# One table product per tile in the binning of edges, and message sums over 64-row halves

## The chip, the core and the metric

The kernel runs on one core of a Trainium2 chip. Its time is the device time of one execution in microseconds (us). The engines are TensorE (PE, with its weight loads PEld), VectorE (DVE), ScalarE (ACT), GpSimd (POOL) and SyncE (SP, which here only issues transfers).

## The reference

One graph layer over N = 100,000 nodes with 160 features and E = 25,000 edges (200 tiles of 125 edges):

```python
h = jnp.maximum(_layernorm(x, axis=-1), 0.0)
s, v = h[:, :64], h[:, 64:].reshape(N, 32, 3)
skip_s, skip_v = s @ W_skip0, einsum('nmi,mk->nki', v, W_skip1)
s, v = s @ W_nl0, einsum('nmi,mk->nki', v, W_nl1)
w = relu(edge_feature @ W_fc1) @ W_fc2
xs, xv = s[dst], v[dst]                       # gather per edge
tp = concatenate([...products of w, xs, xv and the edge's direction...])
agg = jax.ops.segment_sum(tp, src, num_segments=N) / 32.0
out_s = agg[:, :96] @ W_out_s + skip_s        # and the same for v
x = x + concatenate([silu(out_s[:, :64]), sigmoid(out_s[:, 64:])[:, :, None] * out_v])
```

The sources of the edges are uniform over the nodes, so 128 nodes have about 32 edges.

## The kernel before, in words

The core runs three stages, one after the other.

**Binning** (200 tiles of 125 edges) finds for every group of nodes the list of its edges. There are 392 bins of 256 nodes, with 128 slots each. For tile t, DVE writes the one-hot `bin_hot` (125 edges x 392 bins, `bins_of`, line 647). TensorE keeps running counts in two PSUM tiles `p_cnt` by three products per tile: `tri_rest` of this tile, `ones_bf` of this tile into the other buffer's turn, `tri_before` of a later tile (`count`, line 1042). DVE multiplies `bin_hot` with the counts and sums (line 659), which gives each edge its `rank` in its bin. Then a one-hot over the 128 slots is built from the rank twice: once scaled by the tile's number (`slot_t`, on ACT in two steps, `off_slot` line 899 and `slot_t` line 892) and once by the edge's row in the tile (`slot_r`, on POOL, line 496). Two products (`table`, line 1049) add them into `p_tile` and `p_row`. DVE combines the two into the table `slots_i` (line 671), which raises `b_fin`; TensorE and the rest of the edge stage wait for it. The tiles are in a ring of 8 (`BR`); the first 8 and the last 8 are written out, the others are in a loop.

**Edges** (50 groups of 4 tiles) computes the message of each edge and stores it in a table in HBM. Its code is not changed.

**Nodes** (98 macros of 1,024 nodes, 4 bins each) works in a software pipeline over the macros. POOL fetches the messages of macro i+2 with four indirect DMAs of 128 rows (`fetch`, line 529), then raises the variances of i+2 to the power -0.5 (`ln_n`, line 535, output `n_rstd`). DVE, in the order of its program, does `gate(i-1, 1)` (764, 765), `shift_n` (628, `n_bias`), `norm_last` (802), `residual` (772), `stats_n(i+2)` (610, then small sums 613 to 624), three one-hots `hot` of 128 slots x 256 nodes (752) between the small sums, `gate(i, 0)`. ACT normalizes (958), copies transposed features (965, 966), makes the sigmoids (985) and the fourth one-hot in two steps (`distances` 972, `last_hot` 979). TensorE transposes (1176, 1177), multiplies by the skip weights (1184, 1188) and adds the messages by products with the one-hots (`add`, 1199). Every engine runs its own list in order; the semaphores between them set who waits.

## Time and profile before

| | |
|---|---|
| three runs, us | 1364.35, 1365.98, 1367.78 (median 1365.98) |
| profiled execution, us | 1356.92, span of the core 1355.0 |
| busy share | PE 94%, PEld 84%, DVE 89%, ACT 79%, POOL 80% |
| mean granted TensorE clock | 0.984 of full speed |
| binning | from 23.8 to 193.9 us of the span (200 tiles) |
| edges | to about 600 us |
| nodes | to 1355 us (98 macros) |

The shares are means over three stages. In each stage it matters which wait ends last, so the stages are read apart.

### The profile page before, as it was taken

Reading aid. Unit: us, or ns where it says so; the run is one execution under the profiler, and the core shown is the slowest. Engines: PE = TensorE matmul, PEld = TensorE weight load, DVE = VectorE, ACT = ScalarE, POOL = GpSimd, SP = SyncE. Lnnn points to the kernel's source line nnn. Section 1 sums busy time; section 2 is a strip of 40 time slices with the busy share of each in tenths; the row PEclk is TensorE's granted clock in tenths of the full one; section 3 lists DMA queues with packets and bytes.
Section 4 is the critical chain, followed back from the end, with each engine's and each line's share of the span. In section 5 each row is a group of like instructions: output and inputs, shape, how many; then the busy total and the mean of one; then the engine's idle time right before and its main releaser. Section 6 shows DMA issues by size and latency. Waiting matters only on the chain.

```text
span 1355.0 us, 35147 instructions
## 1 busy us (share of the span) xinstructions
PE 1271.0 (94%) x9057; PEld 1142.1 (84%) x9057; DVE 1207.4 (89%) x4348; ACT 1071.5 (79%) x2574; POOL 1080.8 (80%) x1054
## 2 busy tenths in 40 slices
PE   3999979999999999977999999999999999999997
PEld 2777758888888888867899999999999999998996
DVE  6999988888889888856899999999999999999996
ACT  3999977888888888846788788878888888787785
POOL 6999988888878778417788888888888888888883
PEclk9999998999999999988999999999999999999999
DMA  3000003444434444325787887878777787878774
GB/s 109 1 0 0 0 23 83 109 111 113 108 104 118 109 113 108 91 71 140 215 241 227 231 230 230 239 225 240 227 233 228 232 231 233 238 229 234 227 233 128
DMA packets 90918, 212.25 MB, mean 157 GB/s; under 512 B 15030, under 2 KB 56281, under 8 KB 90878
## 3 DMA queue, kind: packets, MB, share of 16 engines
q1 hardware_dynamic: 62462, 155.23, 37.1%
q0 software_dynamic: 28416, 56.56, 17.6%
q8 instruction: 16, 0.26, 0.1%
q14 instruction: 24, 0.20, 0.0%
HBM read 127.73 MB, written 84.00 MB: 156 GB/s over the span
## 4 chain that ended last, share of the span: by engine, by line
PE 50%; POOL 18%; issue 13%; DMA 8%; ACT 5%; DVE 3%; ACTq 0%; POOLq 0%; SPq 0%; DVEq 0%
POOL mg L529 17%; PE bank L1042 7%; DMA mg<-messages,slot_m 7%; PE bank L1105 5%; PE bank L1049 5%; PE bank L1199 5%; PE bank L1184 4%; PE bank L1158 4%; PE bank L1134 3%; PE bank L1122 3%; PE bank L1089 3%; PE bank L1118 2%; PE bank L1120 2%; ACT nn L958 2%; PE bank L1176 2%
## 5 line engine op out<-in xcount | busy, mean ns | idle before, releaser
L529 POOL DMA_INDIRECT mg<-messages,slot_m x392 | 444.8, 1135 | 121.4 <-issue 110.2
L958 ACT ACTIVATE nn<-xb,n_bias,n_rstd 128x160 f32<-128x160 f32 x588 | 300.6, 655 | 22.3 <-DVE n_bias L628 21.4
L1199 PE MATMUL bank<-mg,hot 128*128 128x192 f32 x1568 | 299.2, 334 | 11.6 <-DVE hot L752 11.6
L1184 PE MATMUL bank<-wsk_a,nt_a 128*128 128x160 f32 x1568 | 294.8, 311 | 4.0 <-DVE ob L765 3.0
L1199 PEld LDWEIGHTS bank<-mg,hot 128*128 128x128 f32 x1568 | 251.7, 191 | 11.8 <-DVE hot L752 11.8
L480 POOL DMA_INDIRECT xg<-x,dst_g x200 | 207.4, 1037 | 61.9 <-issue 56.6
L1184 PEld LDWEIGHTS bank<-wsk_a,nt_a 128*128 128x128 f32 x1568 | 226.4, 192 | 13.2 <-issue 9.0
L610 DVE BATCH_NORM_STATS2 n_stat<-xb 128x6 f32<-128x160 f32 x784 | 186.6, 310 | 4.0 <-DMA xb<-x 3.8
L535 POOL TENSOR_TENSOR n_rstd<-n_sum,neg_half 128x8 f32<-128x8 f32 x98 | 163.7, 1671 | 15.4 <-DVE n_sum L624 13.4
L496 POOL TENSOR_SCALAR slot_r<-iota_slot,rank,row_no 125x128 bf16<-125x128 f16 x200 | 160.0, 804 | 6.1 <-DVE rank L659 0.5
L1176 PE MATMUL bank<-ident,nn 128*128 128x128 f32 x784 | 136.0, 296 | 26.1 <-ACT nn L958 21.9
L1176 PEld LDWEIGHTS bank<-ident,nn 128*128 128x128 f32 x784 | 113.3, 207 | 50.1 <-ACT nn L958 43.7
L965 ACT ACTIVATE nt_a<-bank 128x512 f32<-128x512 f32 x196 | 115.7, 590 | 40.7 <-PE bank L1177 38.7
L772 DVE TENSOR_TENSOR ob<-ob,xb 128x1280 f32<-128x1280 f32 x98 | 145.5, 1484 | 0.1
L1188 PE MATMUL bank<-wsk_z,nt_z 128*128 128x64 f32 x784 | 130.1, 248 | 0.0
L1188 PEld LDWEIGHTS bank<-wsk_z,nt_z 128*128 128x128 f32 x784 | 128.5, 191 | 0.0
L882 ACT ACTIVATE hn<-xg,e_bias,e_rstd 125x160 f32<-125x160 f32 x200 | 108.9, 653 | 17.9 <-DVE e_bias L628 17.9
L659 DVE CUSTOM_DVE_ANT_0 rank_junk<-bin_hot,bank 125x392 bf16<-125x392 bf16 x200 | 112.3, 561 | 4.6 <-PE bank L1042 1.4
L918 ACT ACTIVATE tpt<-bank 128x375 f32<-128x375 f32 x200 | 99.5, 497 | 13.1 <-PE bank L1105 11.8
L985 ACT ACTIVATE sg<-bank 128x384 f32<-128x384 f32 x196 | 94.2, 481 | 18.8 <-PE bank L1199 17.3
L752 DVE TENSOR_SCALAR hot<-iota_local,mg 128x256 f32<-128x256 f32 x294 | 93.8, 348 | 16.6 <-DMA mg<-messages,slot_m 16.4
L972 ACT ACTIVATE off<-iota_local,mg 128x256 f32<-128x256 f32 x98 | 49.7, 507 | 74.1 <-DMA mg<-messages,slot_m 74.0
(147 smaller groups left out, 2976.7 us busy)
## 6 DMA issues: line engine op xcount, KB each, us to landing
xb<-x SPq DMA_DIRECT2D x97, 640.0 KB, 6.0
out_dram<-ob SPq DMA_DIRECT2D x97, 640.0 KB, 3.6
messages<-msg SPq DMA_DIRECT2D x50, 390.6 KB
mg<-messages,slot_m POOLq DMA_INDIRECT x392, 5.2
ef<-edge_feat_t SPq DMA_DIRECT2D x50, 125.0 KB, 6.0
xg<-x,dst_g POOLq DMA_INDIRECT x200
xb<-x SPq DMA_DIRECT2D x1, 420.0 KB
out_dram<-ob SPq DMA_DIRECT2D x1, 420.0 KB
```

What stands on the lines that cost most here:

```text
L480: pool.indirect_dma_start(xg[:, b, t, :], None, x[:, :], bass.IndirectOffsetOnAxis(ap=dst_g[:, b, t:t + 1], axis=0)).then_inc(e_x[b], 16)
L496: pool.tensor_scalar(slot_r[:, k % GE, :], iota_slot[0:ET, :], rank[:, k:k + 1], row_no[:, 0:1], ALU.is_equal, ALU.mult).then_inc(b_row, 1)
L529: pool.indirect_dma_start(mg[:, u, k, :], None, messages[:, :], bass.IndirectOffsetOnAxis(ap=slot_m[:, u, k:k + 1], axis=0)).then_inc(n.g[ ...
L535: pool.tensor_tensor(n_rstd[:, u, :], n_sum[:, u, 4, :], neg_half[:, :], ALU.pow).then_inc(n.pw, 1)
L610: last = dve.bn_stats(stat[:, t, :], rows[:, t, :])
L772: dve.tensor_tensor(ob[:, u, :, :], ob[:, u, :, :], xb[:, u, :, :], ALU.add).then_inc(n.res, 1)
L958: last = act.activation(nn[:, u % 2, h, :, g % 4], xb[:, u, g, :], ACT.Relu, bias=n_bias[:, u, g:g + 1], scale=n_rstd[:, u, g:g + 1])
L965: act.activation(nt_a[:, h, :], q_t[h], ACT.Relu)
L1176: pe.transpose(q_t[h][:, t * P:(t + 1) * P], nn[:, u % 2, h, 0:P, t], ident[:])
L1184: pe.matmul(z[:, t, 0:F], nt_a[:, h, t * P:(t + 1) * P], wsk_a[:], start=(t % 2 == 0), stop=False, skip_group_check=True)
L1188: pe.matmul(z[:, 2 * j:2 * j + 2, F:Z], nt_z[:, h, :], wsk_z[:, 2 * V * j:2 * V * j + 2 * V], start=False, stop=every, skip_group_check=True)
L1199: last = pe.matmul(q_z[h][:, t, 0:Z], hot[:, u % 2, g // 2, (g % 2) * P:(g % 2) * P + P], mg[:, u, g // 2, 0:Z], start=False, stop=True, s ...
```

## The change

Two parts of the program are rewritten.

In binning, `slot_t`, `slot_r` and their two products become one one-hot `slot_v` and one product per tile, with values that hold the row within a block of 10 tiles. The block is found otherwise: after each block, DVE adds to `empty` where the table is still zero, by one more operation per 10 tiles on the PSUM table. Each bin now counts two groups of 128 nodes at once: `bin_hot` carries the weight 16 for one and 2 to the power -12 for the other, and POOL splits the sum, 5 tiles at a time, by seven small operations, into `slot` (0 to 63 or 64 to 127), which ACT waits for (`b_dec`). The ring is 20 tiles, and the table product runs 10 tiles behind the counts. Constants and the statistics of the first two edge groups stand in another place. The code after the last tile is longer.

In the nodes, a slot list has 64 slots for 128 nodes, so a one-hot is 128 x 128; DVE makes all four and ACT none. A message sum is a product over 64 rows, in the order t = 0, 2, 1, 3, so that neighbours use different halves of the rows.

```diff
-        bin_hot = sb("bin_hot", [ET, BR, NB], BF16)
+        bin_hot = sb("bin_hot", [ET, BR, NB], F16)
...
-                def tile_b(t, k):
-                    wait(pool, b_tab, t - GE + 1)
-                    pool.wait_ge(b_rank, t + 1)
-                    pool.sem_inc(s_held, 1)
-                    pool.tensor_scalar(slot_r[:, k % GE, :], iota_slot[0:ET, :], rank[:, k:k + 1], row_no[:, 0:1],
-                                       ALU.is_equal, ALU.mult).then_inc(b_row, 1)
+                def tile_b(t, k, q):
+                    if k % BATCH == BATCH - 1:
+                        pool.wait_ge(b_rank, t + 1)
+                        pool.tensor_tensor(both[:, b, :], ranks, unit[:, tiles], ALU.mult).then_inc(b_split, 1)
+                        pool.tensor_tensor(share[:, b, :], ranks, unit_odd[:, tiles], ALU.mult).then_inc(b_share, 1)
...
+                        pool.tensor_tensor(slot[:, first:k + 1], evens[:, b, :], share[:, b, :], ALU.add).then_inc(b_dec, 1)
...
-                    dve.tensor_scalar(bin_hot[:, k, :], iota_bin[0:ET, :], bin_of[:, bass.ds(t, 1)], None,
-                                      ALU.is_equal).then_inc(b_hot, 1)
+                    dve.tensor_scalar(bin_hot[:, k, :], iota_bin[0:ET, :], bin_of[:, bass.ds(t, 1)],
+                                      weight[:, bass.ds(t, 1)], ALU.is_equal, ALU.mult).then_inc(b_hot, 1)
...
-                stats_e(0, 0)
-                stats_e(1, 1)
-                shift_e(0, 0)
...
+                def tile_b(t, k, q):
+                    if k % BLOCK == 3 and not (isinstance(t, int) and t < BR):
+                        dve.wait_ge(b_tab, t - 13)
+                        dve.scalar_tensor_tensor(out=empty[:, r, :], in0=p_tab[r], scalar=0.0, in1=empty[:, r, :],
+                                                 op0=ALU.is_equal, op1=ALU.add).then_inc(b_empty, 1)
...
+                    if isinstance(t, int) and t == BATCH:
+                        stats_e(0, 0)
+                    if isinstance(t, int) and t == BLOCK + BATCH:
+                        stats_e(1, 1)
+                    if isinstance(t, int) and t == BR - 1:
+                        shift_e(0, 0)
...
-                    wait(act, b_tab, t - GE + 1)
-                    wait(act, b_off, t)
-                    act.wait_ge(b_rank, t + 1)
-                    act.activation(off_slot[:, k % GE, :], iota_slot[0:ET, :], ACT.Abs, bias=rank[:, k:k + 1],
+                def tile_b(t, k, q):
+                    act.wait_ge(b_dec, BR // BATCH * q + k // BATCH + 1)
+                    act.activation(off_slot[:, k % 2, :], iota_slot[0:ET, :], ACT.Abs, bias=slot[:, k:k + 1],
                                    scale=-1.0).then_inc(b_off, 1)
-                    if tile_exists(t - 1):
-                        slots_of(t - 1, (k - 1) % BR)
+                    wait(act, b_tab, t - BLOCK + 1)
+                    act.wait_ge(b_off, t + 1)
+                    r = k % BLOCK
+                    act.activation(slot_v[:, r, :], off_slot[:, k % 2, :], ACT.Relu, bias=row_no[:, r:r + 1],
+                                   scale=neg_row[:, r:r + 1]).then_inc(b_slot, 1)
...
-                    for o, slot in ((p_tile, slot_t), (p_row, slot_r)):
-                        last = pe.matmul(o, slot[:, k % GE, :], bin_hot[:, k, :], start=False, stop=False,
-                                         skip_group_check=True)
-                    last.then_inc(b_tab, 1)
+                    pe.matmul(p_tab[k // BLOCK % 2], slot_v[:, k % BLOCK, :], bin_hot[:, k, :], start=False, stop=False,
+                              skip_group_check=True).then_inc(b_tab, 1)
...
-                    if tile_exists(t - 2):
-                        table(t - 2, (k - 2) % BR)
+                    if tile_exists(t - BLOCK):
+                        table(t - BLOCK, (k - BLOCK) % BR, q if k >= BLOCK else q - 1)
...
-                        for t in range(4):
-                            g = 4 * h + t
-                            last = pe.matmul(q_z[h][:, t, 0:Z], hot[:, u % 2, g // 2, (g % 2) * P:(g % 2) * P + P],
-                                             mg[:, u, g // 2, 0:Z], start=False, stop=True, skip_group_check=True)
+                        pe.wait_ge(n.hot, i + 1)
+
+                        for t in (0, 2, 1, 3):
+                            slots = slice(CAP * (t // 2), CAP * (t // 2) + CAP)
+                            pair = 2 * h + t % 2
+                            last = pe.matmul(q_z[h][:, t, 0:Z], hot[slots, u % 2, pair, :], mg[slots, u, pair, 0:Z],
+                                             start=False, stop=True, skip_group_check=True)
```

On ACT in the binning loop, before (two tiles; `off_slot` is the distance of each slot number to the rank, the second step turns it into a one-hot):

```order
L898 REGISTER_ALU [waits b_off,b_tab]
L899 ACTIVATE off_slot<-iota_slot,rank 125x128 [waits b_rank]
L892 ISA
L892 ACTIVATE slot_t<-off_slot,tile_no,neg_tile 125x128
L293 REGISTER_ALU
```

And after, in the same place:

```order
L971 ACTIVATE off_slot<-iota_slot,slot 125x128 [waits b_dec]
L311 ISA
L974 REGISTER_ALU [waits b_tab]
L976 ACTIVATE slot_v<-off_slot,row_no,neg_row 125x128 [waits b_off]
L971 ACTIVATE off_slot<-iota_slot,slot 125x128 [waits b_dec]
```

Before, the second step stood one tile behind the first (`slots_of(t - 1)`) and did not wait for the instruction in front of it; now it takes the output of the instruction directly in front of it and waits for its end (`b_off`). The first step waits for POOL (`b_dec`) and no longer for DVE (`b_rank`).

On DVE behind the last tile, before: the first row waits for the end of all products (`b_end`), the third writes the table and raises `b_fin`, the fourth belongs to the edge stage.

```order
L659 ISA rank 125x1
L667 TENSOR_REDUCE most<-bank 125x1 [waits b_end]
L669 CAST most_i<-most 125x1 [waits b_most]
L671 SCALAR_TENSOR_TENSOR slots_i<-bank,tab_row 128x392 [waits b_rows_sb]
L844 RECIPROCAL vec_r<-vec_r 125x200 [waits s_sqrt]
```

And after (`s_dve_steps` is DVE's wait for its own instruction before):

```order
L733 TENSOR_SCALAR whole<-bank 125x392 [waits b_end]
L734 TENSOR_SCALAR whole<-whole 125x392 [waits s_dve_steps]
L735 TENSOR_REDUCE most<-whole 125x1 [waits s_dve_steps]
L736 SCALAR_TENSOR_TENSOR rest<-bank,whole 125x392
L738 TENSOR_REDUCE most<-rest 125x1 [waits s_dve_steps]
L741 SCALAR_TENSOR_TENSOR empty<-bank,empty 128x392 [waits b_rows_sb]
L741 SCALAR_TENSOR_TENSOR empty<-bank,empty 128x392
L744 TENSOR_SCALAR most<-most 125x1 [waits s_dve_steps]
L746 SCALAR_TENSOR_TENSOR tab_row<-empty,tab_row 128x392 x2
L749 TENSOR_TENSOR most<-most 125x1 [waits s_dve_steps]
L750 TENSOR_TENSOR empty<-tab_row 128x392
...
L752 TENSOR_SCALAR slots_i<-empty 128x392
```

Two operations of 392 columns stood between the end of the products and the table; now there are eleven, most of them one behind the other, and four on a single column (one is in the line of dots).

## Rows read from the trace of the kernel before

**Rows 1.** Busy time by stretch: stretch, its length, busy us (and instructions) by engine, PEclk, DMA

```profile
60.00:120.00 60.00, 60.00 (x364) 43.83 (x362) 58.66 (x218) 56.38 (x146) 58.02 (x74) 1.00 0.00 0
...
800.00:900.00 100.00, 96.67 (x675) 91.91 (x674) 94.47 (x336) 81.71 (x202) 83.44 (x68) 1.00 0.79 230
```

**Rows 2.** Timeline, one tile of binning: start us, us, engine, line, operation

```profile
101.16 0.33 PE L1042 MATMUL bank<-bin_hot,tri_before 125*125 125x392 bf16 x1
...
101.30 0.37 DVE L647 TENSOR_SCALAR bin_hot<-iota_bin,bin_of 125x392 bf16<-125x392 f16 x1
...
101.64 0.56 DVE L659 CUSTOM_DVE_ANT_0 rank_junk<-bin_hot,bank 125x392 bf16<-125x392 bf16 x1
```

**Rows 3.** Timeline, the start of binning

```profile
7.33 0.78 DVE L591 TENSOR_TENSOR vec_sq<-vec 125x600 f32<-125x600 f32 x1
...
12.48 1.01 DVE L647 TENSOR_SCALAR bin_hot<-iota_bin,bin_of 125x392 bf16<-125x392 f16 x4
...
22.02 1.00 DVE L610 BATCH_NORM_STATS2 e_stat<-xg 125x6 f32<-125x160 f32 x4 [5.29 <-DMA xg<-x,dst_g]
...
23.84 0.56 DVE L659 CUSTOM_DVE_ANT_0 rank_junk<-bin_hot,bank 125x392 bf16<-125x392 bf16 x1
...
23.95 1.95 ACT L882 ACTIVATE hn<-xg,e_bias,e_rstd 125x160 f32<-125x160 f32 x4 [14.45 <-DVE e_bias L628]
...
24.55 0.56 DVE L659 CUSTOM_DVE_ANT_0 rank_junk<-bin_hot,bank 125x392 bf16<-125x392 bf16 x1
...
25.71 0.79 ACT L899 ACTIVATE off_slot<-iota_slot,rank 125x128 f32<-125x128 f16 x2
```

**Rows 4.** Timeline, the end of binning

```profile
190.53 0.86 ACT L892 ACTIVATE slot_t<-off_slot,tile_no,neg_tile 125x128 bf16<-125x128 f32 x2
...
192.65 0.57 DVE L667 TENSOR_REDUCE most<-bank 125x1 f32<-125x392 f32 x1 [2.55 <-PE bank L1073]
...
193.32 0.56 DVE L671 SCALAR_TENSOR_TENSOR slots_i<-bank,tab_row 128x392 int32<-128x392 f32 x1
```

**Rows 5.** Timeline, one macro of the nodes, POOL and DVE

```profile
901.73 1.68 POOL L535 TENSOR_TENSOR n_rstd<-n_sum,neg_half 128x8 f32<-128x8 f32 x1
...
903.44 0.17 DVE L628 SCALAR_TENSOR_TENSOR n_bias<-n_sum,n_rstd 128x8 f32<-128x8 f32 x1
...
904.27 1.49 DVE L772 TENSOR_TENSOR ob<-ob,xb 128x1280 f32<-128x1280 f32 x1
...
904.91 1.67 POOL L529 DMA_INDIRECT mg<-messages,slot_m  x1 [0.31 <-issue]
...
908.80 0.16 DVE L624 SCALAR_TENSOR_TENSOR n_sum<-n_sum 128x8 f32<-128x8 f32 x1
...
909.11 1.68 POOL L535 TENSOR_TENSOR n_rstd<-n_sum,neg_half 128x8 f32<-128x8 f32 x1
```

**Rows 6.** Waits from 700 to 1300 us: total, times, longest

```profile
POOL mg L529 <- issue: 91.3, 324, 1.2
...
POOL n_rstd L535 <- DVE n_sum L624: 3.8, 7, 1.2
```

**Rows 7.** Timeline, TensorE: a product over 64 rows (edges), one message sum (nodes)

```profile
402.32 0.65 PE L1134 MATMUL bank<-wfc,hid 64*125 64x224 f32 x4
...
402.89 0.30 PEld L1105 LDWEIGHTS bank<-ident,tp 125*128 125x128 f32 x3 [0.28 <-issue]
...
900.33 1.28 PEld L1199 LDWEIGHTS bank<-mg,hot 128*128 128x128 f32 x8
```

**Rows 8.** Groups by line: busy us, mean ns of one, idle before

```profile
L529 POOL DMA_INDIRECT mg<-messages,slot_m x392 | 444.8, 1135 | 121.4 <-issue 110.2 <-DMA messages<-msg 11.2
...
L752 DVE TENSOR_SCALAR hot<-iota_local,mg 128x256 f32<-128x256 f32 x294 | 93.8, 348 | 16.6 <-DMA mg<-messages,slot_m 16.4
...
L647 DVE TENSOR_SCALAR bin_hot<-iota_bin,bin_of 125x392 bf16<-125x392 f16 x200 | 71.0, 356 | 0.0
...
L516 POOL TENSOR_TENSOR cr_a<-w4xv,hat 125x256 f32<-125x256 f32 x50 | 31.0, 619 | 36.3 <-DVE w4xv L684 36.3
```

More of the change, by code:

```diff
@@ new lines, in _ @@
+                dve.reduce_max(most[:, 0:1], whole[:], AX_X)
+                link(dve.scalar_tensor_tensor(out=rest[:], in0=total, scalar=1.0 / W_EVEN, in1=whole[:],
+                                              op0=ALU.mult, op1=ALU.subtract))
+                dve.reduce_max(most[:, 1:2], rest[:], AX_X)
+                dve.wait_ge(b_rows_sb, 1)
+                for r in range(2):
+                    last = dve.scalar_tensor_tensor(out=empty[:, r, :], in0=p_tab[r], scalar=0.0, in1=empty[:, r, :],
+                                                    op0=ALU.is_gt, op1=ALU.mult)
@@ new lines, in _ @@
+                link(last)
+                dve.tensor_scalar(most[:, 2:3], most[:, 1:2], SHARE, None, ALU.mult)
+                for r in range(2):
+                    last = dve.scalar_tensor_tensor(out=tab_row[:, r, :], in0=empty[:, r, :], scalar=2.0 * BLOCK * ET,
+                                                    in1=tab_row[:, r, :], op0=ALU.mult, op1=ALU.add)
+                link(last)
+                dve.tensor_tensor(most[:, 3:4], most[:, 0:1], most[:, 2:3], ALU.max)
+                link(dve.tensor_tensor(empty[:, 0, :], tab_row[:, 0, :], tab_row[:, 1, :], ALU.add))
@@ L674, in products @@
+                dve.tensor_copy(most_i[:], most[:, 3:4])
+                dve.tensor_scalar(slots_i[:], empty[:, 0, :], float(ET * NT), None, ALU.min).then_inc(b_fin, 1)
                 def products(p, c):
```

219 lines of the change are left out of this document (121 added, 98 removed).

## The prediction

> **What bounds the kernel now.** I read the busy time by stretch first, then a timeline of each stage, because three stages follow each other and the means of the page mix them. In binning [rows 1] PE is busy for all of 60 us with 364 products, which is 5 products per tile and so 72.8 tiles: 0.824 us a tile, 0.166 us a product. DVE (58.7) and POOL (58.0) look just as full, so one tile has to be read closely. `tri_before` starts at 101.16 and lasts 0.33, and the next `rank` starts at 101.64, 0.15 behind its end; `bin_hot`, which stands between two `rank`, started at 101.30, 0.34 before [rows 2]. At the start of the stage, where nothing had to be waited for, two `rank` stand only 0.71 apart with a `bin_hot` between them [rows 3]. So DVE needs 0.71 and TensorE sets 0.83. At the end of the stage [rows 4] the last one-hots of ACT end at 191.39, DVE starts its final part at 192.65 and ends it at 193.88, where the edge stage begins.
>
> The nodes are over half of the time. There PE is busy 97%, DVE 94% and ACT 82% of a stretch [rows 1], and TensorE looks like the bound. POOL shows the lowest share but one. Its timeline says otherwise: from one `n_rstd` to the next it takes 7.38 us (901.73 to 909.11) [rows 5]. In that time it has the 1.68 of `n_rstd`, four fetches of 1.135 in the mean [rows 8] and four gaps of 91.3/324 = 0.28 before them [rows 6]: 1.68 + 4.54 + 1.13 = 7.35. Of 600 us it waits for DVE's `n_sum` 3.8 [rows 6]. So POOL's own list is the bound of the nodes. One fetch takes 1.67: it starts at 904.91, while DVE's `residual` (904.27 to 905.76, two inputs from SBUF) runs. `residual` follows `n_bias` (903.44), which follows the end of `n_rstd` (903.41) [rows 5], so this meeting is tied to POOL's own cycle. DVE is the second bound: from `n_bias` to the end of `n_sum` (903.44 to 908.96) 5.52, plus 1.68 of POOL and two hand-overs of about 0.1, is 7.3.
>
> **The change, nodes.** POOL's list stays as it was: four fetches of 128 rows, one `n_rstd`. So nothing that TensorE or ACT save shortens the cycle. What they save: a message sum is 8 weight loads in 1.28, 0.16 each [rows 7]. Over 64 rows the trace has a neighbour: four products of 224 columns over 64 rows take from 402.32 to 402.89, when the next weight load begins after 0.28 of pause [rows 7], 0.57 in place of 4 x 0.187 = 0.75 (0.16 for 192 columns is 0.187 for 224). The pairs overlap, and the pause is paid once. For 8 instructions of 192 columns I get 4 x 0.16 + 0.28 = 0.92 in place of 1.28, some 0.7 per macro with both halves. The Trainium skill (TensorEngine Tiling (Array Packing), Key Properties) says that tiles work in parallel and that a change of the tiling mode drains the engine, which agrees with the overlap and the 0.28. By its factor of two alone (Theoretical Speedup) the sums would cost 1.28 less per macro. Neither is on the path. ACT loses its two steps and its wait for the fetch; it was not on the path either. DVE makes four one-hots of 128 columns for three of 256. A `hot` takes 348 ns for 256 columns of 4 bytes, `bin_hot` 356 for 392 of 2 bytes [rows 8]; both fit a fixed part of 0.22 and a rate of two or four elements per cycle of about 1 ns. Two `hot` start 0.26 apart; with 128 columns I take 0.195, so 4 x 0.195 = 0.78 for 0.79: nothing. What is left is the ramp at the start and the last macros, where TensorE and ACT are on the chain: four sums in the last macros, 0.36 each, and about 1 us at the start. Nodes: -2.5 us (from -8, if the few waits of POOL went too, to 0).
>
> **The change, binning.** TensorE: 4 products, 0.663 a tile. It stops being the bound; three others are near.
> - ACT. The second step now waits for the end of the first. Two `off_slot`, the second of which waits for the first, took 0.79 together, 0.40 each with no gap [rows 3]; two `slot_t` took 0.86, so one follows another after 0.38 [rows 4]. A tile costs 0.40 + 0.01 + 0.39 = 0.80 (0.78 at least, 0.85 if such a wait costs 0.05).
> - DVE. 0.71, plus the operation on `empty` (a 392-wide one that reads PSUM is 0.57 with its tail [rows 4], 0.48 without) each ten tiles, 0.05, plus what the second per-partition scalar of `bin_hot` costs, which no row shows (0 to 0.06), plus meetings with POOL's small operations (0 to 0.05). 0.76 to 0.87; I take 0.81, near the low end, since `bin_hot` was only 0.04 longer in the mean with POOL busy without a break.
> - The ring through DVE and TensorE: `rank` 0.56 with its sum [rows 3], 0.15 to TensorE (taken like the way back), two products 0.33, `tri_before` 0.33, 0.15 back [rows 2]: 1.52 for two tiles, 0.76.
>
> Behind ACT's new wait stands only its own next tile. But TensorE's list is in order: its `table` product waits for `slot_v` of ten tiles before, behind it stand the counts of the next tile, and DVE's `rank` waits for those. So DVE can be at most some ten tiles ahead of ACT, and the slower of the two sets the pace.
>
> Start: DVE made 21 instructions from 7.33 to 13.49 (12.48 + 1.01), 0.29 each. It then waited for gathers and their statistics until 23.84 [rows 3]. Now 34 instructions stand ahead of the first `rank`, seven of them tiny: about 16.5. The statistics (22.02 to 23.84, 1.8 each) lie between tiles. The path of ACT: `rank` of tile 4 at 21.1 (1 us of that for the slower clock at the start), POOL's seven small operations 1.8 (estimated at 0.25 each; 0.62 for 256 columns [rows 8] is the upper end, nothing the lower), so ACT starts at 23.0. 20 tiles take 16, two waits behind the statistics 3.7, the normalization 1.95 [rows 3]: 44.7. 180 tiles at 0.80: 188.7. The path of DVE: tile 20 at 37.5, 180 x 0.81 = 145.8, POOL 1.9, five tiles of ACT 4.0: 189.2. Two paths this close hold each other up now and then, so I add 2: 191, as before (191.39).
>
> End: two operations of 392 columns took 1.23. Now there are eleven. At 0.56 each they are 6.2, at the 0.36 of `bin_hot` 3.9; half of them read PSUM and most wait for the one ahead, I take 5.9: +4.7 (2.7 to 5.0). Everything of the edge stage waits for it. Binning: +4.7 with the tiles at no gain, rounded to +5 (from -2 to +18).
>
> **Sum.** +5 - 2.5 = +2.5 on the profiled execution, 1356.92 (a span of 1355.0 and 1.9 around it) to 1359.4. That execution lies 9.1 under the median of the runs, 1365.98, so I say 1368.5. Edges: no instruction changes, 0.
>
> **Rivals.**
> 1. DVE is the bound of binning: the second scalar costs 0.06 and the small operations of POOL hold up `bin_hot`. DVE at 0.87: 37.5 + 156.6 + 5.9 = 200.0, +9 more: +11.5, 1377. For it: both engines meet in SBUF, as the fetch of 1.67 shows. Against: `bin_hot` at 356. It decides from 0.83 on. The Trainium skill (SBUF — State Buffer, SBUF: two separate sides) says that DVE in a two-port mode and a GpSimd operation exclude each other for the whole instruction; the residual agrees, `bin_hot` beside an operation of POOL that is always there does not. Chance 0.22.
> 2. The narrower one-hots do not get cheaper: four at 0.26 add 0.25 to DVE's 7.3, the cycle becomes 7.5, 95 x 0.15 = +14: 1380 to 1383. Two widths that fit one fixed part speak against it. Chance 0.06.
> 3. TensorE is a bound of the nodes after all: 0.7 x 98 = -69, 1302. POOL's 7.35 of 7.38 speaks against it. Chance 0.04.
> 4. Faster without that: ACT at 0.78, DVE under it, and POOL's late cycles gone: -4 - 8 + 4.7, about -8, 1358. Chance 0.13.
> 5. The forecast, 1363 to 1374. Chance 0.55.
>
> **How the numbers follow.** What a measurement can tell is about 0.3%, 4.1 us, so faster is under 1361.9, slower over 1370.1. Faster: rivals 3 and 4, 0.17. Slower: rivals 1 and 2, and a third of the forecast, 0.45. The rest, 0.38. The range leaves out rival 3, the lower half of rival 4 and the tails of 1 and 2: 1360 to 1381. The forecast alone: 1363 to 1374.
>
> **What the changed profile would show.** Cycle of `n_rstd` 7.38 as before, one fetch in four at 1.67, with PE near 88% in the nodes. In binning, PE with gaps in each tile, 0.80 to 0.83 a tile, ACT without gaps; first `rank` near 16.5; last one-hot near 191; 5.9 from `b_end` to `slots_i`. I am wrong if the cycle of the nodes moves by over 0.05, or a tile costs under 0.78 or over 0.85.

## The result and the profile after

| | before | changed |
|---|---|---|
| median of 16 runs each, us | 1360.35 (1356.57 to 1367.78) | 1371.02 (1368.91 to 1374.50) |
| profiled execution, us | 1356.92, span 1355.0 | 1372.43, span 1370.6 |
| mean granted TensorE clock | 0.984 | 0.978 |

The ratio is 1.0077, 95% interval 1.0065 to 1.0088: slower by 10.7 us. The forecast of 1368.5 lies close to the 1371.0, but it was 2.5 over a median of three runs (1365.98) that the longer series puts at 1360.35. So the sign was right and the time lies inside 1363 to 1374, but the size of the change was not right: +2.5 forecast, +10.7 measured. Between the two profiled spans it is +15.6, because the profiled execution of the kernel before lies 3.4 under its median and that of the changed kernel 1.4 over its own.

Where the 15.6 lie is read from the first and last instructions of each stage, in the timeline:

| | before | changed | difference |
|---|---|---|---|
| first `rank` | 23.84 | 16.25 | -7.6 |
| last one-hot of ACT ends | 191.39 | 195.80 | +4.4 |
| DVE starts its last part | 192.65 | 197.71 | +5.1 |
| TensorE starts the edges | 193.93 | 203.61 | +9.7 |
| first `n_rstd` of the nodes | 592.95 | 603.91 | +11.0 |
| last `n_rstd` | 1331.75 | 1348.41 | +16.7 |
| end of the span | 1355.0 | 1370.6 | +15.6 |

Two places make it: the end of binning, and the cycle of the nodes. (The row of the first `n_rstd` moves between executions: in the kernels below whose code is the same up to there it comes at 601.9 to 606.2.) The timeline of POOL and DVE in one macro (start, duration, engine, line, operation), first the fourth fetch and the first pair of `hot` in the kernel before, in the macro of [rows 5]:

```profile
908.14 0.95 POOL L529 DMA_INDIRECT mg<-messages,slot_m  x1 [0.30 <-issue]
```

```profile
907.86 0.61 DVE L752 TENSOR_SCALAR hot<-iota_local,mg 128x256 f32<-128x256 f32 x2
908.39 0.15 DVE L619 TENSOR_TENSOR n_sum<-n_sum 128x8 f32<-128x8 f32 x1
```

And the changed kernel:

```profile
907.22 1.02 POOL L565 DMA_INDIRECT mg<-messages,slot_m  x1 [0.19 <-issue]
908.54 1.66 POOL L565 DMA_INDIRECT mg<-messages,slot_m  x1 [0.30 <-issue]
910.50 0.95 POOL L565 DMA_INDIRECT mg<-messages,slot_m  x1 [0.30 <-issue]
911.75 1.06 POOL L565 DMA_INDIRECT mg<-messages,slot_m  x1 [0.30 <-issue]
912.84 1.67 POOL L571 TENSOR_TENSOR n_rstd<-n_sum,neg_half 128x8 f32<-128x8 f32 x1
```

```profile
907.89 1.49 DVE L852 TENSOR_TENSOR ob<-ob,xb 128x1280 f32<-128x1280 f32 x1
...
911.40 0.17 DVE L649 TENSOR_TENSOR n_sum<-n_stat 128x8 f32<-128x8 f32 x1
911.49 0.48 DVE L832 TENSOR_SCALAR hot<-iota_local,mg 128x128 f32<-128x128 f32 x2
911.88 0.18 DVE L653 TENSOR_TENSOR n_sum<-n_sum 128x8 f32<-128x8 f32 x1
...
912.05 0.47 DVE L832 TENSOR_SCALAR hot<-iota_local,mg 128x128 f32<-128x128 f32 x2
912.45 0.15 DVE L658 SCALAR_TENSOR_TENSOR n_sum<-n_sum 128x8 f32<-128x8 f32 x1
...
914.55 0.17 DVE L662 SCALAR_TENSOR_TENSOR n_bias<-n_sum,n_rstd 128x8 f32<-128x8 f32 x1 [0.36 <-POOL n_rstd L571]
```

From one `n_rstd` to the next it is now 7.48 (905.36 to 912.84; 73 of the 79 periods from 700 to 1300 us are 7.5, where 71 of 80 were 7.4). Three fetches last what they did (1.02, 1.66, 0.95); the fourth, at 911.75, lasts 1.06 where it lasted 0.95. `n_rstd` starts 0.03 after its end, while the last `n_sum` had ended at 912.60. DVE waits 0.36 for `n_rstd` ahead of `n_bias`. The waits from 700 to 1300 us (total, times, longest) say the same of the whole stage, against [rows 6]:

```profile
POOL mg L565 <- issue: 90.1, 320, 1.3
...
PE bank L1240 <- DVE ob L845: 42.4, 78, 1.4
DVE n_bias L662 <- POOL n_rstd L571: 27.4, 80, 0.5
...
POOL n_rstd L571 <- DVE n_sum L658: 3.1, 9, 0.9
```

POOL waits for `n_sum` 3.1 of 600 us: its own list is the bound, as before, and it became 0.10 longer. TensorE, which had 97% to do, has 88% (528.7 of 600 us, 3996 products) and waits for DVE: what the change saves there is worth nothing in time.

Binning, the start, in the tiles in which nothing has to be waited for, against [rows 3]:

```profile
11.25 1.26 DVE L681 TENSOR_SCALAR bin_hot<-iota_bin,bin_of,weight 125x392 f16<-125x392 f16 x4
...
16.25 0.55 DVE L717 CUSTOM_DVE_ANT_0 rank_junk<-bin_hot,bank 125x392 bf16<-125x392 f16 x1
...
16.73 0.38 DVE L681 TENSOR_SCALAR bin_hot<-iota_bin,bin_of,weight 125x392 f16<-125x392 f16 x1
17.02 0.55 DVE L717 CUSTOM_DVE_ANT_0 rank_junk<-bin_hot,bank 125x392 bf16<-125x392 f16 x1
```

Two `rank` stand 0.77 apart, 0.06 more than before. `bin_hot` has a second per-partition scalar. And its end, against [rows 4]:

```profile
193.82 0.51 PE L1106 MATMUL bank<-bin_hot,slot_v 125*128 125x392 f16 x1 [0.37 <-ACT slot_v L976]
...
195.31 0.49 ACT L976 ACTIVATE slot_v<-off_slot,row_no,neg_row 125x128 f16<-125x128 f32 x1
...
196.16 1.51 PE L1129 MATMUL bank<-zeros_h 125*125 125x392 f16 x4
...
197.71 0.57 DVE L733 TENSOR_SCALAR whole<-bank 125x392 f32<-125x392 f32 x1 [9.47 <-PE bank L1129]
...
200.26 1.03 DVE L741 SCALAR_TENSOR_TENSOR empty<-bank,empty 128x392 f32<-128x392 f32 x2
...
203.20 0.35 DVE L752 TENSOR_SCALAR slots_i<-empty 128x392 int32<-128x392 f32 x1
```

DVE ends its last `rank` at 188.24, sooner than before (190.09), but the last `slot_v` of ACT ends only at 195.80, 7.6 behind it, where it was 1.3. In this tail TensorE has one product of 0.34 every 0.88 from 189.4 us on, and in 193 to 196 us its granted clock is 0.50 of full speed (its level of 1.2 GHz), where it was 1.00 before. The four closing products then take 1.51, for 0.83 before. From 197.71 eleven operations of DVE run one behind another to 203.55. TensorE, ACT and DVE's own preparation of the edges wait for them.

### The profile page after: what moved, and what is told of

The parts are those of the page before. It is cut to its first block, busy times and chain, and to the rows that moved or that the text cites. A ratio compares the mean times of both kernels' runs of the same rounds, so it can differ in the third digit from the quotient of the medians.

```text
span 1370.6 us, 33958 instructions
## 1 busy us (share of the span) xinstructions
PE 1213.3 (89%) x8857; PEld 995.2 (73%) x8857; DVE 1214.9 (89%) x4487; ACT 1004.9 (73%) x2379; POOL 983.2 (72%) x1135
## 4 chain that ended last, share of the span: by engine, by line
POOL 42%; PE 29%; issue 17%; DVE 7%; ACT 2%; DMA 1%; DVEq 1%; POOLq 0%; ACTq 0%; SPq 0%
POOL mg L565 32%; POOL n_rstd L571 8%; PE bank L1161 5%; PE bank L1098 4%; PE bank L1214 3%; PE bank L1190 3%; PE bank L1178 3%; PE bank L1145 2%; PE bank L1174 2%; PE bank L1176 2%; DVE rank_junk L717 2%; PE bank L1198 2%; ACT hn L962 2%; DVE bin_hot L681 1%; PE bank L1218 1%
## 5 line engine op out<-in xcount | busy, mean ns | idle before, releaser
L565 POOL DMA_INDIRECT mg<-messages,slot_m x392 | 453.6, 1157 | 121.1 <-issue 110.0
L1240 PE MATMUL bank<-wsk_a,nt_a 128*128 128x160 f32 x1568 | 298.4, 313 | 55.0 <-DVE ob L845 53.2
L1254 PE MATMUL bank<-mg,hot 64*128 64x192 f32 x1568 | 181.2, 350 | 11.7 <-DVE hot L832 11.7
L1232 PE MATMUL bank<-ident,nn 128*128 128x128 f32 x784 | 147.5, 311 | 35.2 <-ACT nn L1035 30.0
L1232 PEld LDWEIGHTS bank<-ident,nn 128*128 128x128 f32 x784 | 110.2, 210 | 91.6 <-issue 54.0
L1254 PEld LDWEIGHTS bank<-mg,hot 64*128 64x128 f32 x1568 | 123.3, 186 | 25.0 <-DVE hot L832 11.8
L717 DVE CUSTOM_DVE_ANT_0 rank_junk<-bin_hot,bank 125x392 bf16<-125x392 f16 x200 | 111.5, 558 | 3.3 <-PE bank L1098 2.6
L832 DVE TENSOR_SCALAR hot<-iota_local,mg 128x128 f32<-128x128 f32 x392 | 93.6, 283 | 15.9 <-DMA mg<-messages,slot_m 15.9
L1161 PE MATMUL bank<-ident,tp 125*128 125x125 f32 x600 | 103.3, 281 | 3.4 <-DVE tp L788 2.7
L845 DVE TENSOR_TENSOR ob<-bank,sg 128x384 f32<-128x384 f32 x196 | 106.3, 542 | 0.0
```

The source lines that it names most:

```text
L565: pool.indirect_dma_start(mg[:, u, k, :], None, messages[:, :], bass.IndirectOffsetOnAxis(ap=slot_m[:, u, k:k + 1], axis=0)).then_inc(n.g[ ...
L717: dve.tensor_tensor_reduce(out=rank_junk[:, k % 2, :], in0=bin_hot[:, k, :], in1=p_cnt[k % 2], scale=1.0, scalar=0.0, op0=ALU.mult, op1=AL ...
L1161: last = pe.transpose(p_tt[:, i * ET:(i + 1) * ET], tp[:, c, t, TURN[i]:TURN[i] + P], idt)
L1232: pe.transpose(q_t[h][:, t * P:(t + 1) * P], nn[:, u % 2, h, 0:P, t], ident[:])
L1240: pe.matmul(z[:, t, 0:F], nt_a[:, h, t * P:(t + 1) * P], wsk_a[:], start=(t % 2 == 0), stop=False, skip_group_check=True)
L1254: last = pe.matmul(q_z[h][:, t, 0:Z], hot[slots, u % 2, pair, :], mg[slots, u, pair, 0:Z], start=False, stop=True, skip_group_check=True)
```

## The experiments

Theory A: POOL's list is the bound of the nodes, and it grew because one of its fetches meets a one-hot of DVE, that is, runs beside it and is held up. Theory B: DVE's loop is the bound, and the fourth `hot` made it longer. Theory C: the fetch is longer for a reason that has nothing to do with DVE. For binning: P, ACT paces the tiles, or Q, DVE does. A late macro is one whose period is longer than the common one by 0.1 or more. Times are medians; "before" is the kernel before on the same chip in the same rounds. The fourth `hot` and what stands around it:

**1. One operation more on DVE** (n_tiny).

```diff
+                            dve.memset(spare[:], 0.0)
                         for k in bins:
```

> The changed kernel with one more small operation on DVE in each macro of the nodes: a memset of 8 columns ahead of the first pair of hot. It adds about 0.08 us of work to DVE and shifts both pairs of hot by that. Theory A (meeting): in the changed kernel POOL's fourth fetch of a macro lasts 1.05 in place of 0.95 because the third hot starts 0.30 after it; before the change the nearest hot started 0.40 after it and the fetch lasted 0.95. Shifted to 0.38 the meeting ends: fourth fetch 0.95, period of n_rstd 7.38, and the kernel gets about 95 x 0.10 = 10 us faster by one more operation, near 1361. Theory B (DVE's loop of n_rstd, n_bias, statistics, hots and n_sum is the bound): period 7.48 + 0.08 = 7.56, near 1379. Theory C (the fourth fetch is longer for a reason that has nothing to do with DVE's order): period 7.48, near 1371.

1371.95 (ratio 1.0089, 1.0072 to 1.0105). The timeline, POOL and DVE:

```profile
917.89 0.96 POOL L566 DMA_INDIRECT mg<-messages,slot_m  x1 [0.30 <-issue]
919.00 1.66 POOL L572 TENSOR_TENSOR n_rstd<-n_sum,neg_half 128x8 f32<-128x8 f32 x1 [0.15 <-DVE n_sum L659]
```

```profile
917.82 0.33 DVE L834 TENSOR_SCALAR hot<-iota_local,mg 128x128 f32<-128x128 f32 x1
918.07 0.15 DVE L654 TENSOR_TENSOR n_sum<-n_sum 128x8 f32<-128x8 f32 x1
...
918.22 0.67 DVE L834 TENSOR_SCALAR hot<-iota_local,mg 128x128 f32<-128x128 f32 x2
918.61 0.28 DVE L659 SCALAR_TENSOR_TENSOR n_sum<-n_sum 128x8 f32<-128x8 f32 x1
```

The fourth fetch is 0.96 again, so its 1.06 was a meeting, and theory C falls. But the period is 7.50: now DVE pays. The second `hot` lasts 0.33 in place of 0.28, the second pair 0.67 in place of 0.47, and POOL waits 0.15 for `n_sum` (in 64 macros). The other macros of the same run show the exchange: of 76 fourth fetches that start beside a `hot`, 61 last 0.94 to 0.96, and nearly all of their `hot` last 0.31 to 0.34; the other 15 last 1.00 to 1.03, and their `hot` all last 0.28. The expectation that the meeting would simply end was wrong: it changed the one who pays.

**2. All four in the first gap** (n_oneslot).

```diff
-... for b in (range(0, 2), range(2, BPM))]
+... for b in (range(0, BPM), range(0))]
```

> The changed kernel with all four hots in the first of the two gaps between the small n_sum operations, none in the second. Same instructions on DVE. The third hot then starts about 0.13 after the fourth fetch's start and the fourth about 0.32 after it. Theory A: something of the meeting stays, since a hot still begins near 0.30: fourth fetch 0.95 to 1.05, period 7.38 to 7.48, 1361 to 1371. Theory B: 7.48 to 7.56, since a small n_sum now waits for the one before it without cover (about 0.06 us), 1371 to 1377. Theory C: 7.48.

1371.97 (1.0085, 1.0069 to 1.0100). The fourth fetch mostly lasts 1.01 to 1.04, the period is 7.44 to 7.47 in most macros, 7.6 to 7.7 in others, 7.50 in the mean. The fetch and the common period are what theory A expected; the mean and the time lie just outside its ranges, in those of theory B. This run does not tell the two apart, and it won nothing.

**3. The second pair behind the last `n_sum`** (n_behind).

```diff
-                            stats_n(i + 2, (u + 2) % U, hots)
+                            stats_n(i + 2, (u + 2) % U, [hots[0], None])
+                            if hots[1]:
+                                hots[1]()
```

> The changed kernel with the second pair of hots moved behind the last n_sum, so that n_rstd gets its input 0.4 us earlier and the third hot starts about 0.5 after the fourth fetch's start. Theory A: the meeting at 0.30 is gone, fourth fetch 0.95, period 7.38 (POOL's own list), near 1361, and DVE's wait for n_rstd ahead of n_bias grows to about 0.3 to 0.4 with the hots in it. Theory B: the loop gets 0.4 shorter and POOL's list takes over at 7.38 to 7.48. Theory C: 7.48, near 1371.

1370.37 (1.0074, 1.0059 to 1.0090). Period 7.48 (mean 7.48, for 7.51 in the changed kernel), fourth fetch 1.02 to 1.07 in 76 of 79 macros, and POOL waits for `n_sum` once in 600 us, for 0.3. So the meeting is not with the third `hot`, as I had put it for the first three experiments, but with the second: it stands where it stood, 0.07 to 0.09 ahead of the fetch. And theory B falls: `n_sum` now ends 0.5 before POOL takes it, and a loop that is shorter by that changes nothing.

**4. The fourth `hot` back on ACT** (n_acthot), with the steps of before, 128 wide.

> The changed kernel with the fourth hot of each macro given back to ACT, in two steps as before the change but 128 wide; DVE makes three, two in the first gap and one in the second. Theory A, as the trial runs of its order have left it (the fetch lasts 1.05 wherever the square of n_sum starts 0.10 to 0.14 after the fetch, whatever stands behind it): the first pair still ends 0.13 us earlier than its 256-wide forerunner did, so the square still starts at 0.11, the fourth fetch still lasts 1.05 and the period stays 7.48, with DVE's wait ahead of n_bias grown by about 0.2: no change, 1371. Theory B (DVE's loop with its fourth hot is the bound): the loop is 0.20 shorter, period 7.38 (POOL's list), near 1361. Theory D (both engines have some 7.4 us of their own work and each meeting costs one of them 0.1): between, 7.40 to 7.48.

1369.77 (1.0066, 1.0043 to 1.0090):

```profile
925.44 1.06 POOL L568 DMA_INDIRECT mg<-messages,slot_m  x1 [0.30 <-issue]
```

```profile
DVE n_bias L665 <- POOL n_rstd L574: 40.2, 75, 0.6
```

The fetch stays at 1.05, the period at 7.48; only DVE's wait grows, from 27.4 to 40.2 us. The number of one-hots on DVE is not the cause. What is left of the differences to before is their width: two of 256 columns start 0.26 apart, the second 0.02 ahead of the fetch; two of 128 start 0.195 apart, the second 0.07 ahead of it. No run changed the width alone, so this last step is argued and not shown.

**What a meeting costs.** In ten kernels, from 700 to 1290 us, 1053 fetches of more than 0.98 us begin while `residual` (or a half of it) or a `hot` is DVE's latest instruction. All but some 50 of them end 0.88 to 0.96 us after DVE's *next* instruction starts, the others sooner: 1.67 behind the residual (904.91 + 1.67 = 906.58, `bn_stats` at 905.67), 1.30 behind a half of it in c_nodes below, 1.06 here (912.81, the square of `n_sum` at 911.88). That is a count of the long fetches, and it is no rule for all: 193 more begin in the same place and last at most 0.98, most of them in the kernel before (72) and in n_tiny (63). For the second `hot` three cases stand in the traces. In the kernel before it mostly starts 0.00 to 0.03 ahead of the fetch, and fetch and `hot` both keep their length (0.95 and 0.35), though DVE's next start comes 0.25 after the fetch's. In the changed kernel it mostly starts 0.06 to 0.09 ahead, and the fetch is longer. In n_tiny, with 0.05 to 0.08, mostly the `hot` is longer. What decides between the last two is not known.

The Trainium skill (SBUF — State Buffer, SBUF: two separate sides) says that a DVE operation in a two-port mode or with two SBUF inputs and a GpSimd operation exclude each other, and that the first to start holds the ports for its whole instruction. With the residual as the holder the trace agrees (the fetch ends 0.91 after the next start). With the `hot` it does not: all three cases have the `hot` starting first, and one has neither held and one the `hot` itself; and within a fetch of 0.95 us DVE's `hot` are held by 0.05 to 0.2, not for its length.

**5. The residual out of the fetch's way, moved** (n_reslate): behind `gate(i, 0)`.

> The changed kernel with residual of the macro before moved from behind n_bias and DVE's two nn to the end of DVE's round, behind gate of half 0, which is while POOL computes n_rstd. Theory A says that POOL's list is the bound and that 0.70 of it is the second fetch meeting residual (1.67 in place of 0.95). Without that meeting the list is 6.7 to 6.8; DVE, which in a period of 7.48 waits 0.34 for n_rstd, needs 7.1 to 7.2 and becomes the bound: period 7.1 to 7.3, the time 18 to 36 us under the changed kernel, 1335 to 1353. If n_rstd itself is held up by residual instead (its end waits for 0.4 to 0.7), the period is 7.3 to 7.5 and the time 1353 to 1371. Theory B: DVE's list holds the same work and its wait for n_rstd is filled by residual, period about 7.15 too, so this run does not tell A from B, only the length of the second fetch does (0.95 under A).

1865.84 (1.371). The second fetch is 0.96, as expected, and the period 12.8:

```profile
POOL n_rstd L571 <- DVE n_sum L658: 282.3, 47, 6.8
DVE n_stat L644 <- DMA xb<-x: 259.9, 46, 6.4
```

SP loads the next `xb` into the buffer that the residual frees, and it is needed one round later. In the changed kernel the residual starts at 907.89 and the place behind `gate(i, 0)` comes at 913.32, so the move ends it 5.4 us later; `bn_stats` of the next round stands 7.48 behind 909.29, at 916.8, and at 5.9 us from issue to landing the load is then on the path. I had looked at the engines and not at who waits for the residual.

**6. The residual in halves** (p_halves). The same aim, with the second half behind two of the eight `bn_stats` and SP's load ahead of its store.

```diff
                     for t in range(rows.shape[1]):
+                        if between and t == 2:
+                            between()
                         last = dve.bn_stats(stat[:, t, :], rows[:, t, :])
...
-                            residual(i - 1, (u + 3) % U)
+                            residual(i - 1, (u + 3) % U, 0)
```

> The changed kernel with residual as two operations of 640 columns each, the first where it was, the second behind two of the eight bn_stats, and with SP's load of xb ahead of its store of ob. The second fetch starts 0.68 after residual's start and lasts 1.67, because it waits for residual's end. If POOL needs only a short moment near 0.1 to 0.15 after a fetch's start (which is what the fourth fetch shows), the first half is over before that moment (0.7 against 0.8) and the second stands between the moments of the second and the third fetch: the second fetch is 0.95 to 1.1, POOL's list 6.8 to 6.9, and DVE, whose list is 7.1 plus 0.1 for one more operation, sets a period of 7.2 to 7.3, 17 to 27 us faster than the changed kernel, 1344 to 1354. If POOL needs the port for long, both halves meet fetches and the period stays 7.4 to 7.6. If xb's load comes too late (5.9 us from issue to landing, and it is issued 0.5 later by the second half, 0.5 earlier by SP's order), DVE waits for DMA ahead of bn_stats and the period stays near 7.5.

1364.81 (1.0029, 1.0012 to 1.0046), some 6 us under the changed kernel:

```profile
914.49 1.02 POOL L567 DMA_INDIRECT mg<-messages,slot_m  x1 [0.19 <-issue]
915.82 1.00 POOL L567 DMA_INDIRECT mg<-messages,slot_m  x1 [0.30 <-issue]
...
918.37 0.95 POOL L567 DMA_INDIRECT mg<-messages,slot_m  x1 [0.30 <-issue]
920.01 1.66 POOL L573 TENSOR_TENSOR n_rstd<-n_sum,neg_half 128x8 f32<-128x8 f32 x1 [0.69 <-DVE n_sum L662]
```

The second fetch is 1.00 for 1.66: POOL's list is 0.7 shorter. The most common period is 7.37, only 0.11 less (the mean 7.46, with more late macros, for 7.51), and POOL waits 0.69 for `n_sum`. (The profiled execution, 1369.53, is the slowest of twelve, so its mean says less than its common period.) The next bound stood right behind: DVE's loop from `n_bias` to `n_sum`, and POOL's 1.67 behind it.

**7. Both** (c_nodes): the halves and the second pair behind `n_sum`; and **the same on the kernel before** (c_before).

> The changed kernel with residual in halves and the load of xb ahead of the store (which alone gave a second fetch of 1.00 and POOL waits of 0.7 for n_sum, but a period of 7.37), and the second pair of hots moved behind the last n_sum. Theory E (three limits lie within 0.2 us of each other in the nodes: POOL's own list, 7.38 to 7.48 and now 6.75; the loop n_bias, DVE's statistics and hots, n_sum, n_rstd, 7.36, now 0.39 shorter; DVE's whole list): with the first two lowered, DVE's list sets the period: 7.37 less its wait of 0.19 ahead of n_bias, 7.15 to 7.25; the time is 95 x 0.25 = 24 us under the changed kernel, some 1347. Against it: the load of xb takes 5.3 us from issue to landing and is needed 5.9 us after it is issued at a period of 7.37, so that it may hold DVE from 7.0 to 7.3 on (DMA engines 84% busy); then the period is 7.25 to 7.37 and DVE waits for DMA ahead of bn_stats. If the fourth fetch's meeting comes back, 0.1 more.

> The kernel before with the same edits in the nodes: residual in halves, load of xb ahead of the store, and the one hot of the second gap moved behind the last n_sum. It asks what the narrower slots are worth once POOL and DVE are no longer in the way. Before, TensorE was busy 96% of a period of 7.38, which is 7.1 of its own work; DVE's list has the same length as in the changed kernel. If TensorE's 7.1 cannot be packed tighter, because its products wait for gate and nn in turn, the period is 7.3 to 7.38 and the time 1352 to 1361, while the changed kernel with these edits reaches 7.2; if it can, both reach 7.2 and the time is 1343 to 1350, and the narrower slots are worth nothing in the nodes.

c_nodes 1364.87 (1.0036, 1.0022 to 1.0050), no better than the halves alone, and c_before 1368.79 (1.0066, 1.0050 to 1.0081). Busy time of c_nodes from 700 to 1300 us (stretch, then PE, PEld, DVE, ACT, POOL):

```profile
700.00:1300.00 600.00, 530.82 (x4031) 459.54 (x4030) 584.16 (x2177) 440.41 (x1049) 475.23 (x404) 1.00 0.84 232
```

DVE has 584 of 600 us to do and waits 0.5 for `n_rstd`: its list is full at 7.42. My 7.15 to 7.25 had taken DVE's wait off its period and forgotten that two more operations and the meetings (both `nn` 0.91 for 0.71, the first pair 0.55 for 0.47) would fill it. So three limits lie at 7.37 to 7.48: POOL's list, the loop, DVE's list. Taking one away shows the next. On the kernel before the same edits give a shorter common period, 7.28 to 7.31, and many late ones, mean 7.48, and the kernel got slower, not faster:

```profile
ACT off L986 <- DMA mg<-messages,slot_m: 71.4, 77, 1.8
...
PEld bank L1190 <- ACT nn L972: 44.8, 68, 1.4
```

There ACT's `off` stands in its list and waits for a fetch's landing, and TensorE, 572 of 600 us busy, has no time to catch up. This is what the narrower slots seem to buy (no such wait, 40 us of TensorE): room, which the changed kernel itself has no use for. How much of the late cycles is ACT's wait and how much TensorE's load was not separated.

**8. ACT's second step one tile behind** (b_actbehind), with four buffers of `off_slot`.

> The changed kernel with ACT's second step one tile behind the first, as it was before the change, with four buffers of off_slot: slot_v no longer waits for the off_slot just ahead of it. ACT then needs 0.36 to 0.39 for each step, 0.72 to 0.78 a tile in place of 0.82. Theory P (ACT paces binning): the tiles cost 0.83 to 0.78, about 9 us less over 180 tiles, limited by DVE's 0.825 to almost nothing in the middle; Theory Q (DVE paces it: 0.78 between two ranks and 0.47 more for the operation on empty each ten tiles, 0.825): the middle stays 0.825 a tile, only the last tiles, in which ACT has fallen eight tiles behind DVE and takes 0.88 each, come nearer: last slot_v at 189 to 193 in place of 195.3, the time 2 to 6 us under the changed kernel.

1369.78 (1.0068, 1.0046 to 1.0090), which is 1.2 under the changed kernel and no more than the intervals leave open. ACT needs 0.68 a tile (off_slot to off_slot), the middle of binning stays as it was (the last `rank` ends at 188.45 for 188.24), and the last one-hot ends at 193.8 for 195.8. The busy time from 60 to 120 us, changed kernel and this one:

```profile
60.00:120.00 60.00, 57.16 (x288) 30.58 (x289) 59.74 (x224) 57.44 (x147) 19.12 (x101) 1.00 0.00 0
```

```profile
60.00:120.00 60.00, 57.18 (x290) 30.67 (x288) 59.74 (x223) 49.20 (x142) 19.33 (x102) 1.00 0.00 0
```

DVE is full in both, ACT only in the first. The two prices stand apart: ACT takes 0.82 where it waits for nothing (0.41 for each step, one waiting for the other), DVE takes 0.837 in the mean from tile 20 (38.01) to tile 180 (171.86), made of 0.78, 0.47 more each ten tiles for the operation on `empty`, and 0.17 more each twenty. But DVE also starts ahead. In the changed kernel `slot_v` of tile 20 comes 7.8 behind the `rank` of that tile, and ACT works without a wait until it is 6.5 behind, near tile 100; from there it waits about once in ten tiles for POOL's `slot`, that is, for DVE. So P holds for the first half and Q for the second, 0.828 in the mean, and to relieve ACT alone brings only the 2 us of the tail.

**9. `bin_hot` with one scalar** (b_onescalar). It leaves out the weight (and, behind the last tile, sets the measure of an overfull block to zero), so the tables, and with them the addresses of all fetches in the nodes, are others; only binning is to be read from it.

```diff
-                                      weight[:, bass.ds(t, 1)], ALU.is_equal, ALU.mult).then_inc(b_hot, 1)
+                                      None, ALU.is_equal).then_inc(b_hot, 1)
```

> The changed kernel with bin_hot comparing only (one per-partition scalar, no weight; the table and the sums are then not the reference's, and the test for a full block is fed a zero so that the second path is not taken). Theory on the second scalar: it costs 0.06 to 0.07 us per bin_hot, seen at the start of binning, where four bin_hot stand 0.30 apart in place of 0.23. Then two ranks stand 0.72 apart in place of 0.78, DVE needs 0.76 a tile with the operation on empty, and ACT's 0.82 sets the pace alone: DVE waits, first for POOL's slots, and the last one-hot comes at 193 to 195 in place of 195.3, the time at most 2 us under the changed kernel. If DVE alone had set the pace, the last one-hot would come at 184 to 186, 10 us sooner.

Groups by line from 60 to 120 us, changed kernel and this one (busy us, mean ns):

```profile
L681 DVE TENSOR_SCALAR bin_hot<-iota_bin,bin_of,weight 125x392 f16<-125x392 f16 x73 | 27.6, 379 | 0.0
...
L712 DVE SCALAR_TENSOR_TENSOR empty<-bank,empty 128x392 f32<-128x392 f32 x7 | 3.9, 559 | 0.0
```

```profile
L681 DVE TENSOR_SCALAR bin_hot<-iota_bin,bin_of 125x392 f16<-125x392 f16 x74 | 23.5, 318 | 0.0
```

379 and 318 ns: the second scalar costs 0.06, the upper end of my range for it. `rank` to `rank` is 0.71 to 0.72 where DVE does not wait, ACT sets the pace at 0.82 through all of the loop, and the last one-hot starts at 193.72 for 195.31: 1.6 us, as expected, though in executions with the same binning code its end varies by as much (194.4 to 196.0). The whole took 1498.3; in the nodes, where the fetches read other rows, the period is 8.9, which says nothing on the change.

**10. The end of binning rearranged** (b_end).

```diff
+                link(dve.tensor_copy(count_sb[:], total))
...
+                last.then_inc(b_free, 1)
...
-                pe.wait_ge(b_fin, 1)
+                pe.wait_ge(b_free, 1)
```

> The changed kernel with the code behind the last tile rearranged. TensorE is let go once PSUM has been read (the total copied to SBUF, both table halves used by empty), and the rest of the eleven operations runs on DVE in the first round of the edges; and DVE's preparation for the edges (from reciprocal to the scaled weights, 203.47 to 209.25 in the changed kernel) is made while DVE waits for the last one-hots, 9.5 us of idle time. Theory: the eleven operations cost 5.84 in place of 1.23 before the change, all of it on the path, since TensorE, DVE and ACT stand; after the rearrangement TensorE starts 1.7 to 2.2 behind b_end in place of 5.9, and the preparation is off the path as well. First n_rstd of the nodes 8 to 10 us sooner than 603.9, the time 8 to 10 under the changed kernel, 1361 to 1363. If the edge stage's start is bound by something else (ACT's normalization, the gathers), 4 to 6 us.

1360.86 (1.0002, 0.9988 to 1.0015): 10.2 us under the changed kernel and level with the kernel before. The timeline:

```profile
196.29 0.57 DVE L755 COPY count_sb<-bank 125x392 f32<-125x392 f32 x1 [3.37 <-PE bank L1138]
...
197.45 1.04 DVE L758 SCALAR_TENSOR_TENSOR empty<-bank,empty 128x392 f32<-128x392 f32 x2 [0.60 <-ACT tab_row L993]
...
198.55 0.72 PEld L1154 LDWEIGHTS bank<-ident,hn 125*128 125x128 f32 x4 [3.00 <-DVE empty L758]
```

TensorE starts the edges 2.3 behind `b_end`, where it was 5.9, and the first `n_rstd` comes at 591.9 for 603.9. Of these 12.0 us 3.6 lie there, 7.0 behind it in the edge stage (393.3 for 400.3), and 1.4 ahead of it, in tiles whose code is the same. The preparation (5.8 us) now lies in DVE's wait for the last one-hots. The two parts were not run apart, so how much of the 10.2 each gave is not known; the preparation could have been moved in the kernel before as well, so the run does not show that the change's own eleven operations cost 10 us.

**11. All that gave time** (c_best).

> The changed kernel with everything that gave time by itself: in the nodes residual in halves, the load of xb ahead of the store, the second gap's hot behind the last n_sum, and the fourth hot back on ACT; in binning ACT's second step one tile behind the first, and the end rearranged. Sum of the parts: the end gave 10.2 us (1360.9 for 1371.0), ACT one behind 1.2 to 3.5. In the nodes the last trial had DVE without a wait at a period of 7.42, so DVE's own list is the bound there; one hot of 0.20 less makes 7.22 (a fetch held by a half of residual, 1.30 for 1.00, costs POOL nothing, which had 0.41 to spare). 95 x 0.26 = 25 us. Together 1371.0 - 10.2 - 2 - 25 = 1334. If the load of xb, 5.2 us from issue to landing, or POOL's meetings hold the period at 7.3 to 7.4, 1342 to 1352. If the hot on ACT is late for TensorE (ACT waits for the fetch, as it did before the change), many late macros, as in the kernel before with these edits, and 1350 to 1358.

1355.01 (0.9965, 0.9949 to 0.9982), the only version under both kernels. The parts did not add up in the nodes:

```profile
PEld bank L1285 <- ACT nn L1067: 95.6, 80, 2.3
...
ACT off L1081 <- DMA mg<-messages,slot_m: 85.9, 79, 2.1
...
DVE ob L880 <- ACT sg L1094: 20.3, 40, 1.1
```

Of 79 periods 31 are near 7.11, less than in any other kernel, but the mean is 7.45: the `hot` on ACT brought back ACT's wait for the fetch (85.9 us in 79 macros), and TensorE and DVE wait behind it. That was the third of the cases in the expectation for the nodes. From the first `n_rstd` to the last the nodes take 739.7 us, for 744.5 in the changed kernel and 738.8 before: over the kernel before, nothing was won in the nodes.

## Why the prediction came out as it did

- **The base.** +2.5 on 1365.98 gave 1368.5. The median of three runs stood 5.6 over that of sixteen. Right time, wrong difference: two errors that met, which is luck.
- **The sum by stage**, between the profiled executions: binning +9.7 (forecast +5), edges +1.3 (0), nodes +4.6 (-2.5), together +15.6.
- **"POOL's list stays as it was ... the cycle 7.38"** is the step that failed. The instructions stayed; the duration of one did not. I had used the rule that the second fetch meets the residual, and did not ask it of the fourth fetch and the hots, of which the second now starts 0.07 ahead of the fetch and not 0.02. 95 periods of 0.10 are 9.5 us; fewer and shorter late cycles (95 periods sum to 708.5 before, 714.2 after) leave 5.7. "Nodes: -2.5" came out as +4.6, with 1 us won in the last macros.
- **"Wrong if the cycle moves by over 0.05"**: it moved by 0.10, so by the test set beforehand the nodes' part was wrong, though the total was inside its range.
- **TensorE not on the path**: right. 88% busy as forecast; eight products over 64 rows take 0.92 (1.52 before), its busy time per macro fell from 7.17 to 6.62 (0.55, for 0.7 forecast), and no time was saved by it.
- **Four hots of 128 cost what three of 256 did**: right (0.48 and 0.47 for two pairs, 0.61 and 0.34 before); rival 2, 0.25 more for DVE, fell. The fixed part of 0.22 gives 0.28 for 128 columns, as measured; for `bin_hot` before it gives 0.318 and not the 0.356 that I said it fits, and 0.318 is what the version with one scalar shows in experiment 9.
- **Binning, 0.80 to 0.83 a tile**: 0.828, in the range, with ACT at 0.82 as the pace of the first half and DVE at 0.837 as that of the second. I had 0.80 and 0.81. The terms that were too small: the second scalar (0.06; I took less) and ACT's two steps (0.82 together, not 0.80). "ACT without gaps" held for the first half. The last 18 tiles took ACT 0.88 each, which nothing before showed. Together the last one-hot ended at 195.8 for 191, from a start that was right (16.25 for 16.5).
- **Rival 1** (DVE at 0.87, 1377) was half right: its 0.06 for the second scalar is there, its meetings with POOL's small operations are hardly there (two `rank` stand 0.77 apart at the start and mostly 0.78 in the loop). Its +11.5 is near the +10.7 measured, but a part of that lies in the nodes.
- **The end, 5.9**: 5.84. But another 0.7 stands ahead of it, for the closing products (1.51 for 0.83) at the lower clock, which I had taken as it was. "+5" for binning was +9.7: +4.4 at the last one-hot, 0.7 at the closing products, 4.6 at the end.
- **Edges 0**: +1.3 between two executions (400.3 for 399.0), which is less than the 4.1 by which the same code differs there (398.3 to 402.4). TensorE's clock does not explain it: the granted clock was 0.50 for 17 us of the edges before (198 to 215 us), and for less than that in the changed kernel (203.6 to 216 us, and shortly near 248). No error is shown.

## What to carry to other kernels

A list of instructions is not a price: where POOL issues fetches beside DVE, the price of a fetch hangs on which DVE instruction runs when it starts, and how long before it that one started. A shorter DVE instruction that shifts these starts can make the fetch dearer. Ask of every meeting that the trace shows where else the same pair of operations comes close. Where three limits lie within 0.11 us (7.37 to 7.48 here), a change that relieves a fourth is worth nothing, and relieving one of the three shows the next; look at the serial code between stages first, which here gave 10 us for a rearrangement. And take the base from as many runs as the difference needs.

## What was not expected of the hardware

- A fetch that is held up by DVE's `residual` or `hot` ends 0.88 to 0.96 us after DVE's next start; beside `bn_stats` it takes 0.95, so nearly all of a fetch comes behind the moment that it waits for.
- In a meeting of a fetch and a `hot` that starts just ahead of it, neither is longer at 0.00 to 0.03 us between the two starts; at 0.05 to 0.10 either the fetch (0.10 more) or the `hot` (0.05 more) is. A fetch holds DVE by 0.05 to 0.2 only.
- A second per-partition scalar on a 392-column operation of 2-byte elements: 379 ns for 318 (beside a POOL busy for 19 of 60 us; the kernel before, with one scalar and POOL busy for 58 of 60, had 356).
- ACT's pair `off_slot`, `slot_v` takes 0.82 us a tile in the loop, and 0.87 to 0.88 in tiles 10 to 19 and in the last 18, which are written out, with the same instructions. With the second step one tile behind (b_actbehind) it takes 0.68 in both. Why is open; no run was made for it.
